# First task's up weights loaded and split at the end of the sequences' stage, and the last two sequences' scatters issued back to back

## The chip, the cores and the metric

The program runs on one core of one Trainium2 chip. The metric is the device time of one execution in microseconds. A core has five engines that run side by side and meet at semaphores: TensorE (PE; its weight load is listed as PEld), VectorE (DVE), ScalarE (ACT), GpSimd (POOL) and SyncE (SP, which only issues transfers here). ScalarE and GpSimd issue transfers too. A "q" behind an engine's name (SPq, POOLq) is its instruction queue: register loads, semaphore instructions, drains and the issue of transfers.

## The reference

Three stages follow each other. 32 images become 196 tokens each by a product of patches with a matrix, and 77 text tokens are put behind them, so that a sequence has L = 273 tokens of D = 192 channels. An attention block with a gated recurrence and an FFN is added to them. Then comes a layer of 8 experts of which each token takes two:

```python
flat = x.reshape(-1, Cc)
top_w, top_i = jax.lax.top_k(softmax(flat @ router_w.T), 2)
top_w = top_w / top_w.sum(-1, keepdims=True)
for e in range(E):
    w_e = jnp.sum(top_w * (top_i == e), axis=-1)[:, None]
    h = jax.nn.gelu(flat @ w1[e] + b1[e], approximate=False)
    out = out + w_e * (h @ w2[e] + b2[e])
```

All is float32. w1 is 192 x 768 and w2 is 768 x 192 for each expert.

## The kernel before, in words

There are three functions, `patches`, `sequences` and `experts`, each with one block: within a block every engine has its own program, and at a block's end each engine drains and all meet at a barrier before any begins the next one. `Memory` holds what lives across blocks.

`sequences` works on the 32 sequences as a pipeline: a period runs five stages, each for another sequence (f, a, b, t, o from young to old), and the first and last periods, in which some stages have no sequence, are written out. In the last stage a token's two destination rows in the DRAM tensor `dispatched` (`mem.xs`, 194 floats a row: the channels, the token's number and its weight) are known, and GpSimd's `scatter` (line 1185) sends the rows there by six indirect transfers, 3 chunks of 91 tokens times 2 experts. At the end of that period `arrived` makes GpSimd wait until these six have landed and frees the row buffer. The periods of the last two sequences (30 and 31) have only the stage o.

After the last period VectorE makes from the experts' counts the rows at which each expert's last task ends (`tail`, line 931) and the task table (lines 932 to 950): 53 tasks of T = 384 rows, each with its first row in `dispatched` and its expert. SyncE and ScalarE each store four blocks of padding rows (291 KB each) behind the experts' rows (lines 547 to 550 and 1120 to 1123), wait for them, and SyncE waits for the table as well. The block ends with its barrier; the drains and semaphores of it are listed under line 386.

`experts` takes the tasks in order. Two buffers (p = 0, 1) alternate. For a task:

- SyncE, `load_1` (lines 1516 to 1529): reads the row number and the expert number from the table, issues two loads of the task's rows (387 KB), three of the up weights (`task_w1`, 768 KB) and one of the bias (3 KB, out of `mem.b1` in SBUF). `load_2` (lines 1531 to 1535): the down weights and their bias.
- ScalarE, `split_w1` (lines 1598 to 1601): waits for weights and bias and copies the two halves of the weights to `task_w1_hi`, rounded to float32r; `rows_in` does the same with the transposed rows; `up` is the gelu over six groups of 128 hidden channels.
- VectorE, `split_w1` (lines 1548 to 1554): `task_w1_lo`, the remainder, for each half; `rows_in` the same for the rows; `rows_out` adds the down bias and multiplies by the token's weight.
- TensorE, `rows_in` (lines 1656 to 1662): six transposes of the rows; `up` (lines 1664 to 1675): six groups of five products into four PSUM banks in turn, the fifth group after the first one's gelu; `down` (lines 1677 to 1687): 36 products.
- GpSimd, `add` (line 1642): three indirect transfers that add the result to the output rows.

In each engine's program the order is written by hand. What goes ahead of the steady loop is, on SyncE, `load_1(0, 0)`, then the loop's first `load_1(1, 1)` and `load_2(0, 0)`; on ScalarE the following; on VectorE split, rows and weights of task 0, then of task 1.

```python
            split_w1(0, 0, 64)
            rows_in(0, 0)
            split_w1(1, 1, 64)
            up(0, 0)
            rows_in(1, 1)
```

Of the kernel before, what the change touches and what calls it, by code (L numbers as in the profile page):

```python
# [6 lines left out]
B, IMG, P16, CIN, D = 32, 224, 16, 3, 192  # L7
# [4 lines left out]
NCH = L // CH  # L12
# [4 lines left out]
E, F = 8, 768  # L17
# [66 lines left out]
class Memory:  # L84
# [3 lines left out]
    def __init__(self, nc, ctx):  # L88
# [15 lines left out]
        self.qkw = self.sb("qk_norm_w", [CH, 2, DH])  # L104
        self.temp, self.decay = self.sb("temperature", [CH, 1]), self.sb("decay", [CH, H])
        self.b1, self.ld_b1 = self.sb("expert_b1", [128, E, F // 128]), self.sem("expert_b1_loaded")
        self.h0 = nc.dram_tensor("tokens", (B + 2, L, D), f32, kind="Internal").ap()
        self.xs = nc.dram_tensor("dispatched", (E * CAP + T * (IDLE + 1), ROW), f32, kind="Internal").ap()

    def sb(self, name, shape, dt=f32):  # L110
        return self.ctx.enter_context(self.nc.sbuf_tensor(name, shape, dt))

    def sem(self, name):
        return self.ctx.enter_context(self.nc.semaphore(name))
# [257 lines left out]
def sequences(nc, mem, I, out):  # L372
# [13 lines left out]
    with ExitStack() as ctx:  # L386
# [127 lines left out]
        def _(sp):  # L514
# [36 lines left out]
            for b in range(2):  # L551
                sp.wait_ge(ld_h[b], 16 * (B // 2 + 1))
                sp.wait_ge(ld_hb[b], 16 * (B // 2 + 1))
            sp.wait_ge(st_pad, 16 * (IDLE + 2))
            sp.wait_ge(tails, 16 * (E // 2))
            sp.wait_ge(table_ready, 1)


        @block.vector
        def _(dve):  # L560
            V = nc.vector
# [388 lines left out]
            s(V.tensor_copy(table[:, 1, :], ej[:, :]))  # L950
            dve.sem_inc(table_ready, 1)


        @block.scalar
        def _(act):
# [164 lines left out]
            for e in range(1, E, 2):  # L1120
                r = act.value_load(tail[0:1, e:e + 1], min_val=0, max_val=E * CAP - T)
                nc.scalar.dma_start(mem.xs[bass.ds(r, T), :].rearrange("(p c) d -> p (c d)", c=TC),
                                    mem.pad[:, :, :].rearrange("p c d -> p (c d)")).then_inc(act_tails, 16)
            act.wait_ge(act_tails, 16 * (E // 2))


        @block.gpsimd
        def _(pool):
# [63 lines left out]
            def period(f, a, b, t, o):  # L1192
                if b:
                    root(b.n, 0, att_ss, att_rs)
                if t:
                    rank(t)
                if f and a:
                    waiter(pool, a.n)(xln_done)
                    norm(f.n)
                if t:  # L1200
                    numbers(t)
                if b:
                    root(b.n, 1, x1_ss, x1_rs)
                    residual(b)
                if o:
                    scatter(o)
                if f:
                    values(f.n)
                if o:
                    arrived(o.half, o.lane)  # L1210
            norm(0)
            pool.wait_ge(tables, 2)
            periods(pool, none, period)


# [256 lines left out]
def experts(nc, mem, I, out):  # L1472
# [12 lines left out]
    with ExitStack() as ctx:  # L1485
# [3 lines left out]
        xr = sb("task_rows", [128, 2, TC, KT + ROW])  # L1489
        w1, w2 = sb("task_w1", [128, 2, 2, F]), sb("task_w2", [128, 2, NM, D])  # L1490
        b1, b2 = sb("task_b1", [128, 2, NM]), sb("task_b2", [128, 2, D])

        w1s = [sb(f"task_w1_{n}", [128, 2, 2, F], f32r) for n in ("hi", "lo")]
        xts = [sb(f"task_x_t_{n}", [128, 2, T], f32r) for n in ("hi", "lo", "tail")]
# [3 lines left out]
        table = mem.table  # L1498
        ld_x, ld_1, ld_2 = ([sem(f"{n}{p}") for p in range(2)] for n in ("task_rows_loaded", "task_w1_loaded", "task_w2_loaded"))
        x_free, w1_free, b1_free, w2_free, y_free = (sem("task_rows_free"), sem("w1_free"), sem("b1_free"), sem("w2_free"),  # L1500
                                                     sem("task_out_free"))
        tr, xt_hi, xt_lo = sem("task_transposed"), sem("task_xt_hi"), sem("task_xt_lo")
        w1_hi, w1_lo = sem("task_w1_hi"), sem("task_w1_lo")
        l1, gelu, l2, y_add, y_done = sem("up_mm"), sem("gelu_done"), sem("down_mm"), sem("bias_added"), sem("task_out_done")
# [7 lines left out]
        def _(sp):  # L1512
            def expert_of(j):
                return sp.value_load(table[0:1, 1, bass.ds(j, 1)], min_val=0, max_val=E - 1)

            def load_1(j, p):
                row0 = sp.value_load(table[0:1, 0, bass.ds(j, 1)], min_val=0, max_val=E * CAP + IDLE * T)
                e = expert_of(j)
                sp.wait_ge(x_free, j + 1)
                rows = mem.xs[bass.ds(row0, T), :].rearrange("(c p) d -> p c d", c=TC)  # L1520
                sp.dma_start(xr[:, p, :, 0:D], rows[:, :, 0:D]).then_inc(ld_x[p], 16)  # L1521
                sp.dma_start(xr[:, p, :, D:], rows[:, :, 128:]).then_inc(ld_x[p], 16)  # L1522
                sp.wait_ge(w1_free, j + 1)
                w = I["ffn_w1"][bass.ds(e, 1), :, :].rearrange("o k n -> k (o n)")
# [6 lines left out]
            def load_2(j, p):  # L1531
# [3 lines left out]
                sp.dma_start(b2[:, p, :], I["ffn_b2"][bass.ds(e, 1), :].rearrange("o n -> (o n)").partition_broadcast(128)).then_inc(ld_2[p], 16)  # L1535
            sp.wait_ge(mem.ld_b1, 16 * E)
            load_1(0, 0)
            with sp.Fori(0, NPAIR) as i:
# [6 lines left out]
        def _(dve):  # L1545
# [21 lines left out]
            def rows_out(j, u, loads):  # L1567
# [9 lines left out]
                dve.sem_inc(w2_free, 1)  # L1577
            for j in range(2):
                split_w1(j, j)
                rows_in(j, j)  # L1580
                rows_read(j)

# [14 lines left out]
        def _(act):  # L1597
# [10 lines left out]
            def up(j, p):  # L1608
# [4 lines left out]
                act.sem_inc(b1_free, 1)  # L1613
            split_w1(0, 0, 64)
            rows_in(0, 0)
# [117 lines left out]
```

## Time and profile before

| | |
|---|---|
| runs | 2093.61, 2086.01, 2093.51 us; median 2093.51 |
| profiled execution, its own time | 2086.62 us |
| its span, first to last instruction | 2084.8 us |
| busy: PE, PEld | 1910.4 us (92%), 1654.3 us (79%) |
| busy: DVE, ACT, POOL | 1343.1 (64%), 1156.9 (55%), 761.6 us (37%) |
| mean granted TensorE clock | 0.961 |
| patches, sequences, tasks | to 224.0, to 1432.7, to 2084.8 us |

Times in the rows below are microseconds from the start of the span. A row of the timeline has start, duration, engine, line, operation, what it writes and reads, how many instructions are merged into it, and in brackets how long the engine had been idle before it and what ended that. Transfers are asynchronous: the row of a transfer shows its issue, and it lands later. The granted clock is in parts of TensorE's full 2.4 GHz; 0.5 is 1.2 GHz.

### The profile page before, as it was taken

The numbers are of one execution on the slowest core, as the hardware profiler recorded it, in microseconds if no ns is written. First come the engines' busy times: TensorE is split into PE (matmuls) and PEld (weight loads), VectorE is DVE, ScalarE is ACT, GpSimd is POOL, SyncE is SP. The second block draws the span as 40 slices with busy tenths as digits, with TensorE's granted clock in tenths as the row PEclk, the third lists the DMA queues.
The fourth block names the chain that finished last, engine by engine and source line by source line (L and its number), as shares of the span: only waits on it lengthen the run. The fifth ranks groups of instructions, "written<-read, shape, count | busy, mean of one in ns | idle before, by whom it ended". The sixth has DMA issues, their size and how long they took to land. (4 is left out here: it accounts for less than half of the span.)

```text
span 2084.8 us, 46700 instructions
## 1 busy us (share of the span) xinstructions
PE 1910.4 (92%) x15392; PEld 1654.3 (79%) x15392; DVE 1343.1 (64%) x4451; ACT 1156.9 (55%) x2670; POOL 761.6 (37%) x702
## 2 busy tenths in 40 slices
PE   3899489999999999999999999972999999999997
PEld 3897367777777777777777777752999999999997
DVE  4222458898989898989898989832444444444442
ACT  2554346666666666667676766622545454554542
POOL 4100011343444444444444444331344443444444
PEclk9999759999999999999999999985999999999999
DMA  9762300111101111111111111115777778787874
GB/s 251 160 133 61 75 9 18 30 33 29 33 29 33 29 33 29 33 29 33 29 33 29 33 29 33 33 31 158 176 180 185 188 181 192 172 198 175 189 183 91
DMA packets 207606, 187.47 MB, mean 90 GB/s; under 512 B 52532, under 2 KB 186648, under 8 KB 207448
## 3 DMA queue, kind: packets, MB, share of 16 engines
q1 hardware_dynamic: 174808, 155.91, 27.7%
q0 software_dynamic: 32112, 29.23, 9.5%
q10 hardware_dynamic: 576, 1.19, 0.2%
q14 instruction: 81, 0.66, 0.1%
q8 instruction: 29, 0.48, 0.1%
HBM read 140.31 MB, written 48.09 MB: 90 GB/s over the span
## 5 line engine op out<-in xcount | busy, mean ns | idle before, releaser
L1642 POOL DMA_INDIRECT out<-task_out,task_ids x159 | 266.6, 1677 | 386.6 <-DVE task_out L1575 330.4
L1684 PE MATMUL psum<-task_w,task_hidden 128*128 128x192 f32 x1908 | 318.9, 326 | 0.5 <-DVE task_out L1573 0.5
L1684 PEld LDWEIGHTS psum<-task_w,task_hidden 128*128 128x128 f32 x1908 | 308.9, 190 | 0.8 <-issue 0.8
L1185 POOL DMA_INDIRECT dispatched<-rows,dest x192 | 220.0, 1146 | 109.6 <-issue 58.0
L1351 PE MATMUL psum<-back_t,w 96*128 96x273 f32 x1024 | 249.1, 396 | 2.5 <-ACT back_t L1042 2.5
L1351 PEld LDWEIGHTS psum<-back_t,w 96*128 96x128 f32 x1024 | 194.4, 191 | 52.2 <-ACT qk L998 8.0
L1611 ACT ACTIVATE task_hidden<-psum,task_b 128x384 f32<-128x384 f32 x318 | 183.0, 579 | 82.2 <-PE psum L1673 81.4
L1601 ACT ACTIVATE task_w_hi<-task_w 128x768 fp32r<-128x768 f32 x106 | 83.8, 838 | 252.6 <-DMA task_b<-expert_b 252.6
L1148 POOL TENSOR_TENSOR v_ext<-v,gate_tmp 91x576 f32<-91x576 f32 x32 | 37.3, 1165 | 410.9 <-DVE gate_tmp L713 410.9
L352 PE MATMUL psum<-w_class,pixels_t 128*128 128x192 f32 (+1 forms) x840 | 143.7, 338 | 9.1 <-DVE pixels_t L255 9.0
L1573 DVE TENSOR_TENSOR task_out<-psum,task_b 128x192 f32<-128x192 f32 x159 | 56.9, 358 | 147.2 <-PE psum L1684 147.2
L1558 DVE TENSOR_TENSOR task_x_t_lo<-psum,task_x_t_hi 128x384 fp32r<-128x384 f32 x53 | 29.5, 558 | 189.5 <-ACT task_x_t_hi L1606 189.3
L352 PEld LDWEIGHTS psum<-w_class,pixels_t 128*128 128x128 f32 (+1 forms) x840 | 119.0, 166 | 22.9 <-issue 9.3
L745 DVE TENSOR_TENSOR scores<-psum,cst 91x546 f32<-91x546 f32 x192 | 129.5, 715 | 5.7 <-PE psum L1296 5.7
L1673 PE MATMUL psum<-task_x_t_hi,task_w_hi 128*128 128x384 f32 x318 | 115.4, 363 | 8.1 <-DVE task_x_t_tail L1561 8.1
L1551 DVE TENSOR_TENSOR task_w_lo<-task_w,task_w_hi 128x768 fp32r<-128x768 f32 x106 | 96.9, 955 | 35.0 <-ACT task_w_hi L1601 33.2
L1673 PE MATMUL psum<-task_x_t_lo,task_w_hi 128*128 128x384 f32 x318 | 107.8, 339 | 0.0
L1673 PE MATMUL psum<-task_x_t_hi,task_w_lo 128*128 128x384 f32 x318 | 107.8, 339 | 0.0
L1673 PE MATMUL psum<-task_x_t_tail,task_w_lo 128*128 128x384 f32 x318 | 107.4, 338 | 0.0
L1673 PE MATMUL psum<-task_x_t_tail,task_w_hi 128*128 128x384 f32 x318 | 107.2, 337 | 0.0
L1358 PE MATMUL psum<-w,ffn_hidden 128*91 128x192 f32 x512 | 104.1, 326 | 0.3
L250 DVE TENSOR_TENSOR emb<-psum,tok_bias 128x192 f32<-128x192 f32 (+1 forms) x56 | 19.9, 355 | 120.3 <-PE psum L352 102.3
(217 smaller groups left out, 4508.2 us busy)
## 6 DMA issues: line engine op xcount, KB each, us to landing
task_w<-in_ffn_w SPq DMA_DIRECT2D x53, 576.0 KB, 4.2
task_w<-in_ffn_w SPq DMA_DIRECT2D x53, 384.0 KB, 4.4
task_w<-in_ffn_w SPq DMA_DIRECT2D x106, 192.0 KB, 4.5
pixels<-in_x SPq DMA_DIRECT2D x28, 672.0 KB, 12.1
task_rows<-dispatched SPq DMA_DIRECT2D x53, 288.0 KB, 3.3
h<-tokens SPq DMA_DIRECT2D x34, 204.8 KB
h_again<-tokens SPq DMA_DIRECT2D x34, 204.8 KB
out<-h SPq DMA_DIRECT2D x32, 204.8 KB
```

What stands on the lines that cost most here:

```text
L352: last = nc.tensor.matmul(bank[r0:r1, 0:D], xt[:, u % 2, hh, c * 128 + r0:c * 128 + r1], wv[:, hh, rowclass[hh], col, c * D:(c + 1) * D], ...
L745: V.tensor_tensor(sm[:, q % 2, r:r + 2, :].rearrange("p r (g t) -> p r g t", g=GR), mem.psum[0:CH, SC[r]:SC[r] + 2, 0:GR * CW].rearrange(" ...
L1185: PO.indirect_dma_start(out=mem.xs, out_offset=bass.IndirectOffsetOnAxis(ap=di[:, t.lane, q, j:j + 1], axis=0), in_=row[:, t.lane, j, q, : ...
L1351: last = MM(bank[FB[m] + j][:, 0:L], w12[:, kk, j, m * 128:(m + 1) * 128], xb[:, kk, :], start=(kk == 0), stop=(kk == 1))
L1358: MM(bank[2 + q][0:CH, 0:D], hid[:, m, q * CH:(q + 1) * CH], w3[:, m, :], start=(m == 0), stop=(m == 3))
L1551: V.tensor_tensor(w1s[1][:, p, kk, :], w1[:, p, kk, :], w1s[0][:, p, kk, :].bitcast(f32), ALU.subtract).then_inc(w1_lo, 1)
L1573: V.tensor_tensor(ys[:, p, q, :], DOWN[q % 2][:, 0:D], b2[:, p, :], ALU.add).then_inc(y_add, 1)
L1601: nc.scalar.activation(w1s[0][:, p, kk, :], w1[:, p, kk, :], ACT.Copy).then_inc(w1_hi, 1)
L1611: nc.scalar.activation(hid[:, p, m, :], UP[m % 4][:, 0:T], ACT.Gelu, bias=b1[:, p, m:m + 1]).then_inc(gelu, 1)
L1642: nc.gpsimd.indirect_dma_start(out=out, out_offset=bass.IndirectOffsetOnAxis(ap=ids[:, u % 4, q:q + 1], axis=0), in_=ys[:, p, q, :], in_of ...
L1673: last = MM(UP[m % 4][:, 0:T], w1s[w][:, p, kk, m * 128:(m + 1) * 128], xts[x][:, p, :], start=(n == 0), stop=(n == len(parts) - 1))
L1684: last = MM(DOWN[q % 2][:, 0:D], hid[:, p, m, q * 128:(q + 1) * 128], w2[:, p, m, :], start=(m == 0), stop=(m == NM - 1))
```

## The change

The buffers of the up weights, their two split parts and the bias, with the semaphores that belong to them, move to `Memory`, so that they exist during the sequences' stage. In that stage's block SyncE, having issued its padding stores, reads the first task's expert from the table and loads its up weights and bias into buffer 0; ScalarE splits them once they have landed, VectorE takes the remainders. SyncE's wait for the bias loads of all experts moves there too. In the tasks' block the first task's weights are no longer loaded or split; `load_rows` is the part of `load_1` that loads the rows. On GpSimd the wait for the landing of a sequence's scatters is left out in periods that have no stage b, which are those of the last two sequences, and two waits for all scatters of either lane stand at the end of its program.

```diff
--- before.py
+++ after.py
@@ -103,6 +103,11 @@
         self.lnw = self.sb("norm_weights", [KD, 3, 2])
         self.qkw = self.sb("qk_norm_w", [CH, 2, DH])
         self.temp, self.decay = self.sb("temperature", [CH, 1]), self.sb("decay", [CH, H])
+        self.task_w1 = self.sb("task_w1", [128, 2, 2, F])
+        self.task_w1s = [self.sb(f"task_w1_{n}", [128, 2, 2, F], f32r) for n in ("hi", "lo")]
+        self.task_b1 = self.sb("task_b1", [128, 2, F // 128])
+        self.ld_1 = [self.sem(f"task_w1_loaded{p}") for p in range(2)]
+        self.w1_hi, self.w1_lo, self.w1_free = self.sem("task_w1_hi"), self.sem("task_w1_lo"), self.sem("w1_free")
         self.b1, self.ld_b1 = self.sb("expert_b1", [128, E, F // 128]), self.sem("expert_b1_loaded")
         self.h0 = nc.dram_tensor("tokens", (B + 2, L, D), f32, kind="Internal").ap()
         self.xs = nc.dram_tensor("dispatched", (E * CAP + T * (IDLE + 1), ROW), f32, kind="Internal").ap()
@@ -552,8 +557,15 @@
                 sp.wait_ge(ld_h[b], 16 * (B // 2 + 1))
                 sp.wait_ge(ld_hb[b], 16 * (B // 2 + 1))
             sp.wait_ge(st_pad, 16 * (IDLE + 2))
+            sp.wait_ge(mem.ld_b1, 16 * E)
+            sp.wait_ge(table_ready, 1)
+            e = sp.value_load(table[0:1, 1, 0:1], min_val=0, max_val=E - 1)
+            first_w1 = I["ffn_w1"][bass.ds(e, 1), :, :].rearrange("o k n -> k (o n)")
+            sp.dma_start(mem.task_w1[:, 0, 0, :], first_w1[0:128, :]).then_inc(mem.ld_1[0], 16)
+            for half in range(2):
+                sp.dma_start(mem.task_w1[half * 64:(half + 1) * 64, 0, 1, :], first_w1[128:D, :]).then_inc(mem.ld_1[0], 16)
+            sp.dma_start(mem.task_b1[:, 0], mem.b1[:, bass.ds(e, 1), :].rearrange("p o m -> p (o m)")).then_inc(mem.ld_1[0], 16)
             sp.wait_ge(tails, 16 * (E // 2))
-            sp.wait_ge(table_ready, 1)
 
 
         @block.vector
@@ -949,6 +961,12 @@
             s(V.tensor_scalar(ej[:, :], ej[:, :], float(E - 1), None, ALU.min))
             s(V.tensor_copy(table[:, 1, :], ej[:, :]))
             dve.sem_inc(table_ready, 1)
+            for kk in range(2):
+                dve.wait_ge(mem.w1_hi, kk + 1)
+                V.tensor_tensor(mem.task_w1s[1][:, 0, kk, :], mem.task_w1[:, 0, kk, :], mem.task_w1s[0][:, 0, kk, :].bitcast(f32),
+                                ALU.subtract).then_inc(mem.w1_lo, 1)
+            dve.wait_ge(mem.w1_lo, 2)
+            dve.sem_inc(mem.w1_free, 1)
 
 
         @block.scalar
@@ -1121,6 +1139,9 @@
                 r = act.value_load(tail[0:1, e:e + 1], min_val=0, max_val=E * CAP - T)
                 nc.scalar.dma_start(mem.xs[bass.ds(r, T), :].rearrange("(p c) d -> p (c d)", c=TC),
                                     mem.pad[:, :, :].rearrange("p c d -> p (c d)")).then_inc(act_tails, 16)
+            act.wait_ge(mem.ld_1[0], 64)
+            for kk in range(2):
+                A(mem.task_w1s[0][:, 0, kk, :], mem.task_w1[:, 0, kk, :], ACT.Copy).then_inc(mem.w1_hi, 1)
             act.wait_ge(act_tails, 16 * (E // 2))
 
 
@@ -1206,11 +1227,13 @@
                     scatter(o)
                 if f:
                     values(f.n)
-                if o:
+                if o and b:
                     arrived(o.half, o.lane)
             norm(0)
             pool.wait_ge(tables, 2)
             periods(pool, none, period)
+            for lane in range(2):
+                pool.wait_ge(sent[lane], (B // 2) * (16 * 2 * NCH))
 
 
         @block.tensor
@@ -1487,20 +1510,20 @@
         sb, sem, X, Y, c = mem.sb, mem.sem, mem.X, mem.Y, mem.c
         KT = D - 128
         xr = sb("task_rows", [128, 2, TC, KT + ROW])
-        w1, w2 = sb("task_w1", [128, 2, 2, F]), sb("task_w2", [128, 2, NM, D])
-        b1, b2 = sb("task_b1", [128, 2, NM]), sb("task_b2", [128, 2, D])
-
-        w1s = [sb(f"task_w1_{n}", [128, 2, 2, F], f32r) for n in ("hi", "lo")]
+        w1, w2 = mem.task_w1, sb("task_w2", [128, 2, NM, D])
+        b1, b2 = mem.task_b1, sb("task_b2", [128, 2, D])
+
+        w1s = mem.task_w1s
         xts = [sb(f"task_x_t_{n}", [128, 2, T], f32r) for n in ("hi", "lo", "tail")]
         hid = sb("task_hidden", [128, 2, NM, T])
         wt, ids = sb("task_weight", [128, 4, TC]), sb("task_ids", [128, 4, TC], i32)
         ys = sb("task_out", [128, 2, TC, D])
         table = mem.table
-        ld_x, ld_1, ld_2 = ([sem(f"{n}{p}") for p in range(2)] for n in ("task_rows_loaded", "task_w1_loaded", "task_w2_loaded"))
-        x_free, w1_free, b1_free, w2_free, y_free = (sem("task_rows_free"), sem("w1_free"), sem("b1_free"), sem("w2_free"),
-                                                     sem("task_out_free"))
+        ld_x, ld_2 = ([sem(f"{n}{p}") for p in range(2)] for n in ("task_rows_loaded", "task_w2_loaded"))
+        ld_1, w1_free = mem.ld_1, mem.w1_free
+        x_free, b1_free, w2_free, y_free = sem("task_rows_free"), sem("b1_free"), sem("w2_free"), sem("task_out_free")
         tr, xt_hi, xt_lo = sem("task_transposed"), sem("task_xt_hi"), sem("task_xt_lo")
-        w1_hi, w1_lo = sem("task_w1_hi"), sem("task_w1_lo")
+        w1_hi, w1_lo = mem.w1_hi, mem.w1_lo
         l1, gelu, l2, y_add, y_done = sem("up_mm"), sem("gelu_done"), sem("down_mm"), sem("bias_added"), sem("task_out_done")
         waited = sem("task_waits_apart")
         added = [sem(f"out_added{p}") for p in range(2)]
@@ -1513,13 +1536,16 @@
             def expert_of(j):
                 return sp.value_load(table[0:1, 1, bass.ds(j, 1)], min_val=0, max_val=E - 1)
 
-            def load_1(j, p):
+            def load_rows(j, p):
                 row0 = sp.value_load(table[0:1, 0, bass.ds(j, 1)], min_val=0, max_val=E * CAP + IDLE * T)
-                e = expert_of(j)
                 sp.wait_ge(x_free, j + 1)
                 rows = mem.xs[bass.ds(row0, T), :].rearrange("(c p) d -> p c d", c=TC)
                 sp.dma_start(xr[:, p, :, 0:D], rows[:, :, 0:D]).then_inc(ld_x[p], 16)
                 sp.dma_start(xr[:, p, :, D:], rows[:, :, 128:]).then_inc(ld_x[p], 16)
+
+            def load_1(j, p):
+                load_rows(j, p)
+                e = expert_of(j)
                 sp.wait_ge(w1_free, j + 1)
                 w = I["ffn_w1"][bass.ds(e, 1), :, :].rearrange("o k n -> k (o n)")
                 sp.dma_start(w1[:, p, 0, :], w[0:128, :]).then_inc(ld_1[p], 16)
@@ -1533,8 +1559,7 @@
                 sp.wait_ge(w2_free, j + 1)
                 sp.dma_start(w2[:, p], I["ffn_w2"][bass.ds(e, 1), :, :].rearrange("o (m p) n -> p (o m) n", p=128)).then_inc(ld_2[p], 16)
                 sp.dma_start(b2[:, p, :], I["ffn_b2"][bass.ds(e, 1), :].rearrange("o n -> (o n)").partition_broadcast(128)).then_inc(ld_2[p], 16)
-            sp.wait_ge(mem.ld_b1, 16 * E)
-            load_1(0, 0)
+            load_rows(0, 0)
             with sp.Fori(0, NPAIR) as i:
                 for p in range(2):
                     load_1(i * 2 + (p + 1), 1 - p)
@@ -1575,10 +1600,11 @@
                     V.tensor_scalar(ys[:, p, q, :], ys[:, p, q, :], wt[:, u % 4, q:q + 1], None, ALU.mult).then_inc(y_done, 1)
                 dve.wait_ge(y_done, j * TC + TC)
                 dve.sem_inc(w2_free, 1)
-            for j in range(2):
-                split_w1(j, j)
-                rows_in(j, j)
-                rows_read(j)
+            rows_in(0, 0)
+            rows_read(0)
+            split_w1(1, 1)
+            rows_in(1, 1)
+            rows_read(1)
 
             def task(j, u, half):
                 split_w1(j + 2, u % 2)
@@ -1611,7 +1637,6 @@
                     nc.scalar.activation(hid[:, p, m, :], UP[m % 4][:, 0:T], ACT.Gelu, bias=b1[:, p, m:m + 1]).then_inc(gelu, 1)
                 act.wait_ge(gelu, j * NM + NM)
                 act.sem_inc(b1_free, 1)
-            split_w1(0, 0, 64)
             rows_in(0, 0)
             split_w1(1, 1, 64)
             up(0, 0)
```

## Rows read from the trace of the kernel before

**Rows 1.** The page: the chain that ended last, by line (it runs from 1432.7 on).
```profile
PE psum L1684 14%; PE psum L1673 14%; PE psum L1661 1%; PE psum L1659 1%; POOL out L1642 0%; DMA task_b<-expert_b 0%; DMA out<-task_out,task_ids 0%; DVE task_w_lo L1551 0%; SPq L1527 0%; DVE task_x_t_tail L1561 0%; DVE task_x_t_lo L1558 0%; ACT task_w_hi L1601 0%; ACT task_x_t_hi L1606 0%; SPq L1521 0%; SPq L1522 0%
```

**Rows 2.** Windows of 25 us: busy time by engine, granted clock, DMA share, GB/s.
```profile
1460.00:1485.00 25.00, 25.00 (x155) 24.93 (x154) 10.48 (x24) 12.36 (x23) 10.10 (x6) 1.00 0.66 154
```

**Rows 3.** Line 386, end of the sequences' block: count, ns min/median/max, starts.
```profile
L386 DVEq DRAIN  x1: 24/24/24, 1413.9 to 1413.9; - x1
...
L386 POOLq DRAIN  x1: 5457/5457/5457, 1427.0 to 1427.0; - x1
```

**Rows 4.** Timeline, GpSimd, 1411 to 1426: start, duration, idle before it.
```profile
1411.90 0.95 POOL L1185 DMA_INDIRECT dispatched<-rows,dest  x1 [0.30 <-issue]
...
1418.25 0.96 POOL L1185 DMA_INDIRECT dispatched<-rows,dest  x1 [5.40 <-issue]
...
1424.56 0.95 POOL L1185 DMA_INDIRECT dispatched<-rows,dest  x1 [0.30 <-issue]
```

**Rows 5.** Line 1185, the scatter, whole span: time to landing.
```profile
DMA to landing us min/median/max: 2.3/2.4/5.3
```

**Rows 6.** Window 1415 to 1417: last two numbers are DMA share and GB/s.
```profile
1415.00:1417.00 2.00, 0.00 (x0) 0.00 (x0) 0.00 (x0) 0.00 (x0) 0.00 (x0) 0.50 1.02 369
```

**Rows 7.** Chain in order of time, around the first row loads: start, duration.
```profile
1433.33 0.27 SPq L1514
...
1433.89 0.04 SPq L1521
```

**Rows 8.** Timeline of all engines, 1434 to 1451.
```profile
1434.64 0.41 SPq L1522 DMA_DIRECT2D task_rows<-dispatched  x1
...
1437.12 0.53 SPq L1529 DMA_DIRECT2D task_b<-expert_b  x1
...
1438.10 0.85 PE L1661 MATMUL psum<-cst,task_rows 128*128 128x128 f32 x3
...
1441.15 1.58 ACT L1601 ACTIVATE task_w_hi<-task_w 128x768 fp32r<-128x768 f32 x2 [34.68 <-DMA task_b<-expert_b]
1442.02 1.83 DVE L1551 TENSOR_TENSOR task_w_lo<-task_w,task_w_hi 128x768 fp32r<-128x768 f32 x2 [28.31 <-ACT task_w_hi L1601]
1442.31 0.52 SPq L1529 DMA_DIRECT2D task_b<-expert_b  x1
...
1446.68 1.58 ACT L1601 ACTIVATE task_w_hi<-task_w 128x768 fp32r<-128x768 f32 x2 [3.20 <-DMA task_b<-expert_b]
...
1449.57 2.04 ACT L1611 ACTIVATE task_hidden<-psum,task_b 128x384 f32<-128x384 f32 x4
...
1450.83 0.33 PE L1673 MATMUL psum<-task_x_t_hi,task_w_hi 128*128 128x384 f32 x1
```

**Rows 9.** Chain in order of time, 1445 to 1474: TensorE's pieces.
```profile
1445.20 7.52 PE psum L1673 x30
...
1453.05 0.34 PE psum L1661 x3
...
1455.27 7.05 PE psum L1673 x30
...
1462.97 5.85 PE psum L1684 x36
1468.82 5.24 PE psum L1673 x30
```

**Rows 10.** SyncE's padding stores in the timeline, and its loads of their addresses (line 548).
```profile
1409.65 5.48 SPq L549 DMA_DIRECT2D dispatched<-idle_rows  x4
...
L548 SPq TENSOR_LOAD <-tail_row x4: 288/656/1122, 1408.6 to 1413.5; - x4
```

**Rows 11.** GpSimd's drains at the other blocks' ends: line 126 (patches), 1485 (tasks).
```profile
L126 POOLq DRAIN  x1: 41/41/41, 70.0 to 70.0; - x1
...
L1485 POOLq DRAIN  x1: 3852/3852/3852, 2080.7 to 2080.7; - x1
```

**Rows 12.** Window 1445 to 1450; the granted clock follows POOL's busy time.
```profile
1445.00:1450.00 5.00, 4.80 (x16) 4.80 (x17) 2.21 (x5) 3.29 (x4) 0.00 (x0) 0.53 1.02 284
```

## The prediction

> **What bounds the kernel now.** I read the chain of work that ended last first: it is almost wholly TensorE in the two product lines of the task stage [rows 1]. The windows of 25 us agree: from 1460 to 2060 all 24 stretches show TensorE busy for 25.00 of 25 [rows 2]. So whatever moves the start of that train moves the end by as much, and nothing inside it waits for a load. The change touches the start. There the chain turns from TensorE to other queues, so I read the stage's closing line, the timeline around it and the chain's small pieces.
>
> The sequences' block ends at a barrier. VectorE begins its closing drain at 1413.9, GpSimd only at 1427.0, and that drain lasts 5.457 us [rows 3]. So GpSimd alone decides when the next block begins (its drain ends at 1432.46). Before that it issues 12 row scatters, 6 for each of the last two sequences, with a 5.40 us hole after the sixth [rows 4]; between other scatters the hole is 0.30. The hole is a wait for landing: scatters land 2.4 us after their start in the median, 5.3 at most [rows 5], and the sixth, from 1411.90, falls into the stretch in which the padding stores fill the DMA engines (share 1.02, 369 GB/s) [rows 6]. 1411.90 plus 5.3 and about a microsecond of waking up gives the 1418.25 at which the seventh starts.
>
> In the task stage's block SyncE loads a row number and an expert number, issues the first task's two row loads and then its weights and bias [rows 7, 8]. TensorE's six transposes end at 1438.95, yet its first product is at 1445.20 [rows 8, 9]: ScalarE splits the weights first (from 1441.15, when the bias lands), VectorE follows until 1443.85, and only then come their passes over the transposed rows.
>
> **The change part by part.**
>
> (a) The wait after the sixth scatter goes. The seventh follows after 0.30, so the last six move up by 5.40 - 0.30 = **5.10 us**; the last starts at 1419.46 instead of 1424.56. The wait is moved to the end of GpSimd's program, where one for the last six stood already. Behind it stand the drain and the barrier. Landing 2.4 after the start gives 1421.9, the drain of 5.46 ends at 1427.3. The bounds of this term: 5.10 if landing and drain keep their sizes; with the slowest landing, 5.3, 2.9 less, so 2.2. The issue pitch does not stretch with busy DMA engines: the scatters up to 1412.85 had the usual 0.95 us while the stores ran [rows 4, 6]. I take 5.10, since the last scatter would start at 1419.46, after the sixth, queued beside the padding stores, had landed (before 1418.25), and near the end of the new weight load.
>
> (b) SyncE now issues the weight load of task 0 (three transfers and the bias) right behind its four padding stores, which it ends at 1409.65 + 5.48 = 1415.13 [rows 10]. One expert number is to be loaded first; such loads took 0.29 to 1.12 us there [rows 10], so it is ready for the weights at about 1416.3, issues the bias 2.07 later (before, from the end of the row issues, 1434.64 + 0.41, to 1437.12) at 1418.4, and that lands 4.03 us after its start as it did before (1437.12 to 1441.15) [rows 8]: 1422.4. ScalarE splits for 1.58, VectorE is 0.87 behind it and takes 1.83: done at 1425.1. GpSimd's drain covers that until 1427.3, 2.2 us of slack. So the moved load and both splits cost **0**. If the drain were gone, or weights came 2.2 us later, every further microsecond would be lost. The waits that SyncE and ScalarE gain (bias loads, task table, weights) hold up nothing but their own last waits on the padding stores, which the profile shows ended before GpSimd's drain began. The wait that VectorE gains has an empty queue behind it.
>
> (c) In the new block the rows of task 0 are asked for without an expert number ahead of them: 1433.89 - 1433.33 = **0.56 us** [rows 7]. So rows go out 5.66 earlier, and the transposes end at 1433.29.
>
> (d) No split stands between transposes and products. In the second task, whose weights were ready, the transposes end at 1453.39 and the products start at 1455.27, 1.88 later [rows 9]. At task 0 it is 1445.20 - 1438.95 = 6.25. The difference is **4.37 us**. Product one: 1445.20 - 5.10 - 0.56 - 4.37 = 1435.17, that is 10.03 earlier.
>
> (e) Something is given back, since task 1's weights do not move by 10.03. SyncE's queue moves by 5.66 plus the four issues that left it, from 1434.64 + 0.41 = 1435.05 to 1437.12 + 0.53 = 1437.65 [rows 8]: 2.60. The other expert load is only shifted. So task 1's bias is issued at 1442.31 - 8.26 = 1434.05. Landing: 4.03 as for task 0, whose situation (one rows load and one weight load in front) this now is, against 4.37 for task 1 before (1442.31 to 1446.68). ScalarE's split starts at 1438.08; split and the table load ahead of the first gelu take 2.89 (1446.68 to 1449.57), the gelu about 0.55 (four in 2.04, with the wake-up): 1441.5. TensorE's fifth group of products needs that bank; it came 5.63 after the first product (1450.83 against 1445.20) [rows 8, 9], now 1440.80. So TensorE waits there for **0.75 us**, where it did not wait before. Bounds: 0 (a landing a microsecond faster, for less is queued) and 1.1 (4.37).
>
> Everything later (rows and weights of task 2, down weights of task 0, the adds into the output) is paced by TensorE's own progress or moves by at least 8.26, which is covered: the first down products came 17.8 us after the first up product, their weights long loaded [rows 9].
>
> Sum: 5.10 + 0 + 0.56 + 4.37 - 0.75 = **9.3 us**. The profiled execution took 2086.62 us in all, 1.8 over its span of 2084.8: that gives 2077.3. The runs shown are at two levels, 2086.01 and 2093.51 to 2093.61, their median the upper; the profiled one is at the lower. Nothing in the change touches what separates them. From the median: 2093.51 - 9.3 = 2084.2.
>
> **A page against the trace.** The hole after the sixth scatter is 5.40 us, with the padding stores filling the engines [rows 4, 6]. The Trainium skill, DMA: Bandwidth & Descriptors, section Anatomy of one DMA, gives a scatter of this kind about 2.0 us plus bytes over 436 GB/s, for 70 KB an estimate of 2.2 us; by that the hole would be some 1.3 us and the sum 4.1 smaller, 5.2. The trace does not agree: 5.3 us at most.
>
> **Rivals.**
>
> R1, GpSimd's drain grows with what was issued unwaited. For: it is 0.041 us at the first block's end, which had no scatter, 5.457 after six at a time, 3.852 after three at a time [rows 3, 11]. A line through the last two has 0.535 per scatter; twelve would make 8.67, 3.2 more. Gain 6.1: 2087.4. Against: scatters had landed before either drain began.
>
> R2, the weights collide with the scatters. The page named above says, in Issuing engines are not separate DMA queues, that transfers of all queues run on the same 16 engines and interleave. The row with full engines has a scatter landing at 5.3 instead of 2.4 [rows 5, 6]. If the last one meets that in the new load, 2.9 are lost: gain 6.4, 2087.1. Against: the load is 0.77 MB, 2.1 us at 369 GB/s, and is over by about 1421.
>
> R3, the landing wait was never the hole (room in GpSimd's queue, say), so (a) brings nothing. Then the next block begins where it did and 4.2 remains: 2089.3. Against: the hole ends within a few tenths of the longest landing.
>
> R4, TensorE's clock gives more or takes all. The first two up stages take 7.52 and 7.05 us where a later one takes 5.24 [rows 9]: 4.1 us lost; in 1445 to 1450 the granted clock is 0.53, almost all of it the lower of the two levels, 1.2 GHz [rows 12]. If the new timing, with a break at the fifth group, keeps it at the low level longer, each up stage there costs up to 0.32 x 30 - 5.24 = 4.4 us more and a down stage of 36 products about 5.85 (twice 5.85). Slower than before it is from 9.3 us of such loss, two further stages at the low level; three would end 5 us above before, near 2099. For: the idle time before the stage is long in both. Against: before, the clock had risen by the end of that window. In the other direction it gives back up to 4.1: gain 13.4, 2080.1.
>
> **How the numbers follow.** Forecast (gain 8 to 11) 0.58; R1 0.14; R2 0.10; R3 0.05; R4 with more gain 0.08, R4 slower 0.03; 0.02 for the rest. A measurement of this kernel tells 0.5% (10.5 us) from no change, and its own runs are 7.5 us apart. At the upper level 9.3 is 0.44%, within; should the changed kernel's median fall at the lower (2077.3), it is 0.8%. I give the levels even chances. Faster by over 0.5%: forecast 0.58 x (0.5 + 0.5 x 0.2) = 0.35, R4 0.07, half of R1 and R2 about 0.10, all less a little for a range of medians that moves in company: 0.46. Slower 0.03, within 0.51. The range goes from the lower level with some clock gain (2074) to R3 at the upper level (2089.5).
>
> **What would show it.** The seventh scatter 0.3 after the sixth; GpSimd's drain begun at about 1422 and 5.5 long (8.7 would be R1, a start at 1425 R2); VectorE's first split over before the drain's end; transposes at 1431.8; first product near 1435.2, 1.9 after the transposes; a wait under 1.1 us ahead of the fifth group with ScalarE's table load before it. Wrong would be a barrier that waits for VectorE, or first two up stages far from 7.5 and 7.1.

## The result, and the profile after

| | before | changed |
|---|---|---|
| median of 20 runs, us | 2091.82 (2083.84 to 2096.17) | 2083.64 (2076.34 to 2088.01) |
| ratio | | 0.9963, 95% interval 0.9950 to 0.9976 |
| profiled execution, span | 2086.62, 2084.8 | 2079.40, 2077.6 |

The change is worth 0.37%, 7.7 us by the ratio: within 0.5%, as forecast, at 2083.64 us against 2084.2. The sum had 9.3. The page of the changed kernel still ends in TensorE's product lines (its columns are as in [rows 1]):

```profile
span 2077.6 us, 46700 instructions
...
PE 1909.0 (92%) x15392; PEld 1652.3 (80%) x15392; DVE 1342.7 (65%) x4451; ACT 1156.1 (56%) x2670; POOL 761.3 (37%) x702
...
PE psum L1709 14%; PE psum L1698 13%; PE psum L1684 1%; PE psum L1686 1%; POOL out L1667 0%; DMA out<-task_out,task_ids 0%; DMA task_rows<-dispatched 0%; DVE task_x_t_tail L1586 0%; ACT task_x_t_hi L1632 0%; DVE task_x_t_lo L1583 0%; SPq L1543 0%; SPq L1540 0%; DVE task_out L1598 0%; DVE task_out L1600 0%; DVEq L1614 0%
```

Much of the difference between single runs arises ahead of the changed stretch. So I count from S, the start of the first of the last 12 scatters: 1405.47 before, 1407.91 after; S+19.8 is 19.8 us behind it. From S to the end of the span it is 679.3 us before and **669.7** after, 9.6 less, while the 2.44 by which S is later have nothing to do with the boundary.

The end of the sequences' block in the changed kernel, by instruction (count, ns min/median/max, first and last start):

```profile
L391 SPq DRAIN  x1: 7/7/7, 1423.4 to 1423.4; - x1
...
L391 POOLq DRAIN  x1: 5457/5457/5457, 1427.7 to 1427.7; - x1
L391 DVEq DRAIN  x1: 24/24/24, 1430.1 to 1430.1; - x1
L391 SPq EVENT_SEMAPHORE  x1: 17/17/17, 1433.3 to 1433.3; - x1
```

GpSimd's drain lasts 5.457 us as in [rows 3], but starts at S+19.8. Before it was S+21.5; the sum had S+16.4. The barrier opens at S+25.39 instead of S+27.23: 1.84 gained of 5.10. The timeline around it (start, duration, idle before in brackets):

```profile
1414.34 0.96 POOL L1206 DMA_INDIRECT dispatched<-rows,dest  x1 [0.30 <-issue]
...
1415.60 0.97 POOL L1206 DMA_INDIRECT dispatched<-rows,dest  x1 [0.30 <-issue]
...
1421.43 0.53 SPq L567 DMA_DIRECT2D task_b<-expert_b  x1
1421.91 0.96 POOL L1206 DMA_INDIRECT dispatched<-rows,dest  x1 [0.30 <-issue]
1427.24 1.58 ACT L1144 ACTIVATE task_w_hi<-task_w 128x768 fp32r<-128x768 f32 x2 [18.32 <-DMA task_b<-expert_b]
1428.11 1.83 DVE L966 TENSOR_TENSOR task_w_lo<-task_w,task_w_hi 128x768 fp32r<-128x768 f32 x2 [11.95 <-ACT task_w_hi L1144]
1434.08 0.41 SPq L1543 DMA_DIRECT2D task_rows<-dispatched  x1
...
1438.06 0.85 PE L1686 MATMUL psum<-cst,task_rows 128*128 128x128 f32 x3
...
1439.69 0.53 SPq L1555 DMA_DIRECT2D task_b<-expert_b  x1
...
1440.67 0.69 PE L1698 MATMUL psum<-task_x_t_hi,task_w_hi 128*128 128x384 f32 x1 [1.76 <-DVE task_x_t_tail L1586]
...
1443.13 1.58 ACT L1627 ACTIVATE task_w_hi<-task_w 128x768 fp32r<-128x768 f32 x2 [3.31 <-DMA task_b<-expert_b]
...
1446.02 2.67 ACT L1637 ACTIVATE task_hidden<-psum,task_b 128x384 f32<-128x384 f32 x5
```

The seventh scatter follows the sixth after 0.30 and the last starts at S+14.0, as reckoned (answers [rows 4]). It is the landing that is late: for the ten scatters of this stretch from 1410.6 on, in us,

```profile
DMA to landing us min/median/max: 2.4/5.6/6.4
```

where [rows 5] have 2.4 as the median, and where the last scatter of before landed in 2.4. The windows show how busy the DMA engines are beside it (the last two columns are DMA share and GB/s). SyncE has issued its padding stores by 1417.62, but its wait for them ends only at 1423.2; the first task's weights are issued from 1419.22 and have landed by 1427.24:

```profile
1419.00:1421.00 2.00, 0.00 (x0) 0.00 (x0) 0.00 (x0) 0.00 (x0) 1.39 (x3) 0.50 1.07 317
1421.00:1423.00 2.00, 0.00 (x0) 0.00 (x0) 0.00 (x0) 0.00 (x0) 1.57 (x2) 0.50 0.78 192
1423.00:1425.00 2.00, 0.00 (x0) 0.00 (x0) 0.00 (x0) 0.00 (x0) 0.00 (x0) 0.50 1.03 248
```

The bias lands 5.81 us after its issue (1421.43 to 1427.24), not 4.03; ScalarE's and VectorE's splits end at 1429.94, which the drain (until 1433.2) covers by 3.2 us.

In the task stage the chain's TensorE pieces, which answer to [rows 9], and the windows of the granted clock (first number behind GpSimd's busy time):

```profile
1440.67 8.27 PE psum L1698 x30
...
1451.48 5.47 PE psum L1698 x30
...
1457.61 5.85 PE psum L1709 x36
1463.46 5.21 PE psum L1698 x30
```

```profile
1440.00:1445.00 5.00, 4.33 (x14) 4.33 (x14) 1.82 (x6) 1.86 (x3) 0.00 (x0) 0.50 0.81 244
1445.00:1450.00 5.00, 4.59 (x24) 4.32 (x23) 0.83 (x1) 4.48 (x8) 0.00 (x0) 0.82 0.84 233
1450.00:1455.00 5.00, 3.52 (x20) 3.52 (x21) 3.18 (x6) 3.77 (x7) 0.00 (x0) 1.00 0.55 153
```

The first product comes 6.97 us earlier than before, counted from S. The first up stage is 0.75 longer (8.27 against 7.52), since the clock stays at 1.2 GHz for 19 products (0.32 us from one to the next, 0.17 at full speed) instead of 13; the second is 1.58 shorter (5.47 against 7.05), since it does not fall back to that level. So the first down stage is 7.80 earlier. These 0.83 us together cannot be put down to the change: e4 and e7 below, in which no weight load moved and the first product is at S+39.5 and S+39.0, need 16.84 and 16.69 us from the first product to the first down stage, the changed kernel 16.94; the profile of the kernel before needs 17.77. A further 1.84 comes in small change over the 51 tasks after it: a task takes 11.713 us, before 11.750.

### The profile page after: what moved, and what is told of

It is laid out like the page before. It is cut to its first block and busy times, and to the rows that moved or that the text cites. A ratio compares the mean times of both kernels' runs of the same rounds, so it can differ in the third digit from the quotient of the medians.

```text
span 2077.6 us, 46700 instructions
## 1 busy us (share of the span) xinstructions
PE 1909.0 (92%) x15392; PEld 1652.3 (80%) x15392; DVE 1342.7 (65%) x4451; ACT 1156.1 (56%) x2670; POOL 761.3 (37%) x702
```

## Experiments

All times are from S. "+2.4" is the time from a scatter's start to its landing, "short" marks a drain of 0.05 us (an earlier one has done its work), "block end" is SyncE's barrier event, the last column is the span's end minus S. Other than those called timed or given with a median, each kernel here rests on one profile; two profiles of e5 differ by 0.5 in the last column.

| kernel | last scatter starts, lands | GpSimd's last drain starts | block end | first product | first down stage | S to end |
|---|---|---|---|---|---|---|
| before | 19.1, +2.4 | 21.5 | 27.23 | 39.73 | 57.50 | 679.3 |
| changed | 14.0, +5.5 | 19.8 | 25.39 | 32.76 | 49.70 | 669.7 |
| e1 wait only | 14.0, +2.5 | 16.6 | 22.29 | 34.47 | 50.64 | 672.5 |
| e2 weights only | 18.9, +3.1 | 22.4 | 27.96 | 35.48 | 52.17 | 672.2 |
| e3 weights after padding | 14.0, +2.6 | 16.9 | 23.78 | 31.26 | 49.56 | 669.6 |
| e4 buffers only | 18.9, +2.4 | 21.4 | 27.00 | 39.51 | 56.35 | 676.3 |
| e5 early drain | 14.0, +5.4 | 22.4 (short) | 22.64 | 30.06 | 48.06 | 667.9 |
| e6 and split late | 14.0, +5.1 | 22.1 (short) | 22.34 | 29.82 | 47.56 | 667.5 |
| e7 before, early drain | 19.2, +2.4 | 25.8 (short) | 26.02 | 38.99 | 55.68 | 677.5 |
| e8 all three | 14.0, +2.7 | 20.7 (short) | 20.95 | 28.36 | 44.99 | 665.1 |
| e9 gelu table early | 14.0, +2.4 | 20.7 (short) | 20.87 | 28.39 | 45.08 | 665.1 |

**e1, the wait alone.** The kernel before with

```diff
-                if o:
+                if o and b:
                     arrived(o.half, o.lane)
...
             periods(pool, none, period)
+            for lane in range(2):
+                pool.wait_ge(sent[lane], (B // 2) * (16 * 2 * NCH))
```

> The kernel before with the scatter wait moved to the end of GpSimd's program, weights still loaded in the task stage. All times from S, the start of the first of the last 12 scatters; in the kernel before the drain of GpSimd starts at S+21.5 and the first up product is at S+39.7, in the changed kernel S+19.8 and S+32.8. Theory 1 (in the changed kernel the last scatter landed 5.6 us after its start instead of 2.4 because the weight load fills the DMA engines): here it lands in 2.4, the drain starts at S+16.4, 5.1 earlier than before, first product S+34.6. Rival (twelve scatters in a row beside the padding stores pile up on GpSimd's own queue): it lands in 5.6 as well, drain at S+19.8, first product S+38.0.

Theory 1 holds to 0.2 us. Twelve scatters in a row beside the padding stores land no later than six (5.2 us at most, before 5.3). The trace has no landing for the last one; the wait for it is passed at 1419.8, so it needs at most 2.5 us (start at S+14.0, drain at S+16.6). The end of its block, by instruction:

```profile
L386 POOLq DRAIN  x1: 5457/5457/5457, 1420.0 to 1420.0; - x1
L386 SPq EVENT_SEMAPHORE  x1: 17/17/17, 1425.7 to 1425.7; - x1
```

**e2, the weights alone.** The changed kernel with `if o:` put back.

> The changed kernel with the wait after the sixth scatter put back. Both theories: drain of GpSimd starts at S+21.5 as in the kernel before; weights land long before it; the task stage's first product is 0.56 + 4.4 earlier than in the kernel before, S+34.8, and 2 us later than in the changed kernel. If the weight load delays the scatters even with the pause, the drain starts later than S+21.5.

The block ends 0.7 later than before: even with the pause the last scatter needs 3.1 us instead of 2.4, the drain starts 0.8 later. This is not the load, which has landed by 1422.85; in 1423 to 1425 the DMA share is 0.18. What is longer is the scatter's issue, 1.67 us instead of 0.96, and it lies beside the splits of the weights:

```profile
1423.73 1.83 DVE L966 TENSOR_TENSOR task_w_lo<-task_w,task_w_hi 128x768 fp32r<-128x768 f32 x2 [10.52 <-ACT task_w_hi L1144]
1423.85 1.67 POOL L1206 DMA_INDIRECT dispatched<-rows,dest  x1 [0.31 <-issue]
```

Both end at 1425.5, and from the end of its issue the scatter lands in 1.4 us, as before. Whether VectorE's work does it is argued, not shown: no run has this pause without the splits. The first product is at S+35.5, 0.7 behind the expectation, as the block's end is. e1 and e2 alone bring the first product forward by 5.26 and 4.25; together they would give 9.5, the changed kernel has 6.97. The parts spoil each other.

**e3, the same transfers in another order.** In SyncE's program

```diff
             sp.wait_ge(mem.ld_b1, 16 * E)
             sp.wait_ge(table_ready, 1)
+            sp.wait_ge(tails, 16 * (E // 2))
             e = sp.value_load(table[0:1, 1, 0:1], min_val=0, max_val=E - 1)
...
-            sp.wait_ge(tails, 16 * (E // 2))
```

> The changed kernel with SyncE issuing the first task's weights only when its padding stores have landed (S+13.9), two lines swapped. Theory 1: the weights reach the DMA engines about when the last scatter is issued (S+14.0), it lands in 3 to 4 us instead of 5.6, drain at S+17.5, over at S+23; the weights land at S+21 and VectorE ends its splits near S+23.7, so the block ends at about S+23.8 instead of S+25.4. Rival (the scatters' own pile-up): landing stays 5.6, drain at S+19.8, block end S+25.4 as in the changed kernel.

The wait for the padding stores ends at S+14.5. The last scatter lands in 2.6, and the block ends at S+23.78, now by VectorE, whose drain is the last to start:

```profile
L391 POOLq DRAIN  x1: 5457/5457/5457, 1424.5 to 1424.5; - x1
...
L391 DVEq DRAIN  x1: 24/24/24, 1431.2 to 1431.2; - x1
L391 SPq EVENT_SEMAPHORE  x1: 17/17/17, 1431.4 to 1431.4; - x1
```

So the collision of weights and scatters is shown from three sides (5.5 us beside the load, 2.5 without it, 2.6 with the load behind it). The block ends 1.6 earlier, the first product comes 1.5 earlier; that is given back by the clock, which falls to 1.2 GHz in the second up stage (7.03 us instead of 5.47). S to the end is the same, 669.6.

**e4, the buffers alone.** The kernel before with `task_w1`, its two parts and `task_b1` allocated in `Memory`, nothing else.

> The kernel before with the four buffers allocated among those that live across stages, no other change. In the four profiles of kernels with the moved weights a task takes 11.713 us, in the two without 11.750, 1.9 us over 51 tasks; and their pipeline of sequences empties 1.7 us later for the time at which the last full period's scatters start. Theory (the place of the buffers in SBUF does it): here 11.713 and 1.7 later. Rival (something else in the changed code does it, such as the order of SyncE's instructions): 11.750 and no delay. The stage boundary is as in the kernel before: GpSimd's drain at S+21.5, first product S+39.7.

The time per task is 11.713 here too, in the chain's pieces a step of 11.72 from one down stage to the next (before 11.75; means over 44 tasks 11.713 and 11.750):

```profile
1701.11 5.85 PE psum L1687 x36
...
1712.83 5.85 PE psum L1687 x36
```

So the place of the buffers in SBUF is worth 1.9 us of the 9.6. An up stage is 5.21 long instead of 5.25, a down stage 5.85 in both. Why is open. The delay where the pipeline empties does not follow the buffers: the last two distances between scatter starts are 24.9 and 26.2 in the kernel before and in e1, but also 24.9 and 26.3 in e6, which has the buffers moved, and 26.5 and 26.4 in e7, which has not. It goes with the clock: from 1370 to 1390 the granted clock is 0.73 and 0.76 per 10 us in the kernel before (24.9 and 26.2), 0.59 and 0.56 in the changed one (26.1 and 26.7). S to the end is 3.0 less here than in the kernel before; beyond the 1.9 that is 0.2 of the block's end and 0.9 in the first two up stages, where the clock did not fall back.

**e5, GpSimd's drain early.** The changed kernel with

```diff
             periods(pool, none, period)
+            pool.drain()
             for lane in range(2):
                 pool.wait_ge(sent[lane], (B // 2) * (16 * 2 * NCH))
```

> The changed kernel with a drain instruction in GpSimd's program right after its last scatter, ahead of the waits for landing. Theory A (the 5.46 us drain is work of GpSimd that follows any scatter and does not need its landing): it runs from S+15.0 to S+20.4 beside the landing, the drain at the block's end is then as short as at the end of the patches' block, 0.04 us, and the block ends when VectorE's splits do, at about S+22.3 instead of S+25.4: 3 us faster. Theory B (the drain costs 5.46 whenever it stands after scatters): two drains, the second again 5.46, block end between S+25.4 and S+26, no gain.

Theory A: the drain of the block's end is 0.05 us long, and the early one (taken up at 1419.4 while the scatters before it were still being issued) is over at 1435.3, S+22.1, 1.7 later than theory A had it (e7 and e8 say why). The block ends 2.75 us earlier than the changed kernel's:

```profile
L1235 POOLq DRAIN  x1: 15882/15882/15882, 1419.4 to 1419.4; - x1
...
L391 DVEq DRAIN  x1: 24/24/24, 1435.3 to 1435.3; - x1
...
L391 POOLq DRAIN  x1: 52/52/52, 1435.6 to 1435.6; - x1
L391 SPq EVENT_SEMAPHORE  x1: 17/17/17, 1435.8 to 1435.8; - x1
```

The same kernel, timed:

> The changed kernel with GpSimd's drain right behind its last scatter, timed. Its block ended 2.75 us earlier than the changed kernel's, and its first down product of task 0 stood at S+48.1 against 49.7 and 57.5 in the kernel before. With the shorter tasks (1.9 us) and 1.7 lost where the pipeline empties I expect 9.4 + 1.9 - 1.7 = 9.6 us less than before, 0.46%, against 8.2 for the changed kernel. The rival, that the early drain is a shift of the same wait, has 8.2.

2082.68 us in the median of 8, ratio to before 0.9956 (0.9937 to 0.9975), some 9.2 us; block end S+22.59, S to end 668.4. That is near the 9.6, but the interval does not part it from the rival's 8.2; the trace does, by the block's end. The 1.7 in that sum was no effect of the edits (e4).

**e7, the same drain in the kernel before.** One `pool.drain()` between the last scatter and its wait.

> The kernel before with one drain instruction between GpSimd's last scatter (starts S+19.1) and its wait for landing. Theory A (the drain takes 5.46 us from the end of the last issue): it ends at S+25.5 and the block at S+25.7, 1.5 earlier than before. Theory C (from e5, where the early drain ended 8.1 us after the last scatter's start, and from e1 and the kernel before, where the late one ended 8.0 and 7.9 after it): the drain ends 8.0 after the start whichever way, at S+27.1, and the block at S+27.3 as before; the early drain then only takes the landing off the path where landing is late.

The drain ends at 1427.7 + 10.40 = 1438.1, S+25.6, which is 5.4 us after the end of the last issue (S+20.2): theory A, and C is refuted. The block ends 1.2 us earlier than before, 0.3 less than reckoned.

```profile
L1211 POOLq DRAIN  x1: 10399/10399/10399, 1427.7 to 1427.7; - x1
```

In e5 it ended 7.2 after the last issue's end, so beside the weight load GpSimd is held up by another 1.7 us; e8 tests that.

**e6, the split late.** e5, with `split_w1(0, 0)` back at the head of ScalarE's and VectorE's programs of the task stage and out of the sequences'.

> As the run before, but the first task's weights are only loaded in the sequences' stage; ScalarE and VectorE split them at the beginning of the task stage, while the rows are on their way. Theory (the split hides under the rows' load and the transposes, and the block's end then waits only for the drain): block ends at S+22.3 instead of S+22.64, the splits take from S+22.5 to S+25.2, the transposes end at S+28.0, and the first product is at S+29.8 (e5: S+30.06). Rival (split and rows collide on ScalarE or VectorE): first product later than S+30.06.

Block end S+22.34, splits from S+22.4, transposes end S+28.05, first product S+29.82. So the first task's split never needed to be in the sequences' stage: once the weights are there, it fits under the load of the rows.

**e8, all three.** e6 with the order of e3.

> Three edits to the changed kernel together: GpSimd's drain right behind its last scatter, SyncE's weight load only after its padding stores have landed, the split of the first task's weights back in the task stage. Reckoned from S, the start of the first of the last 12 scatters, to the end of the span, which leaves out what varies ahead of it: 679.3 us in the kernel before, 669.7 in the changed one, 667.5 with the first and third edit. If the weight load is what holds GpSimd up (its early drain ended 6.9 to 7.2 us after the last issue's end beside the load, 5.5 in the kernel before with the same drain and no load), the drain now ends at S+20.4, the block at S+20.7 instead of S+22.3, the first product stands at S+28.2 and S to the end is 666.0. Timed: 679.3 - 666.0 = 13.3 less than before, 0.64%. Rival (the 1.5 us come from twelve scatters in a row): block end S+22.3, first product S+29.8, 667.5, 0.56%.

2075.76 us in the median of 7 against 2089.20, ratio **0.9930** (0.9904 to 0.9957), a clear gain over the kernel before; S to end 665.1, 4.6 less than the changed kernel. The block ends at S+20.95, 0.25 behind the expectation; what decides it is the early drain, which ends at 1433.7, 5.4 us after the end of the last issue as in e7. So what held GpSimd up in e5 and e6 was the load beside the last scatters; here it runs from 1428.5, beside the drain alone, and does not lengthen it. Of the 2.4 us less than e6, 1.4 are the block's end; the rest is the clock in the first two up stages (7.96 and 5.47, in e6 7.50 and 7.03):

```profile
L1226 POOLq DRAIN  x1: 14129/14129/14129, 1419.6 to 1419.6; - x1
...
L391 SPq DRAIN  x1: 368/368/368, 1431.0 to 1431.0; - x1
...
L391 POOLq DRAIN  x1: 52/52/52, 1434.0 to 1434.0; - x1
L391 SPq EVENT_SEMAPHORE  x1: 17/17/17, 1434.3 to 1434.3; - x1
```

**e9, the gelu table early.** e8 with a gelu of one column at the head of ScalarE's task program.

> The run before with one small gelu at the head of ScalarE's program of the task stage, so that the table load (1.28 us) no longer stands between the split of the second task's weights and the first gelu. If that chain is what TensorE waits for ahead of its fifth group (0.5 to 1.0 us extra between the 20th and 21st product in e1, e2, e3, e5), the extra is gone and the second up stage starts up to 0.9 earlier than in e8 for the same clock; the rival, that the gap is the clock changing level, keeps it. If a table load follows the copies again, nothing changes.

The first gelu starts 1.22 earlier (S+32.37 against S+33.59), the second up stage does not (S+38.95 against S+38.86). It could not show anything: in e8 TensorE ran at 1.2 GHz through 16 of the first 20 products, in the changed kernel through 19, and both came to the fifth group later than the gelu, without a wait. In e1, e2, e3 and e5 it did wait: the 21st product starts 0.04 us after the end of the first gelu in each of the four, 0.3 to 0.9 later than the 0.17 from one product to the next would have it. Whether the early table saves that is not tried at a clock where it would count.

## Why the prediction was right, and where not

The time and the side came out, in part by luck: one term was sized wrong, another was missing, the clock gave some, and these nearly cancelled.

- **(a), 5.10 predicted, 1.84 measured.** The failed step is "Landing 2.4 after the start gives 1421.9", taken because the last scatter would start "near the end of the new weight load". The load was not near its end: it was issued 0.6 later than reckoned, at S+11.3 to S+13.5, behind the last of the padding stores, and with the stores still under way kept the engines busy until about S+17.5. The scatter landed in 5.5 us, above the 5.3 that was the upper bound. This is R2, which had 0.10; it priced 2.9 of loss, 3.3 were lost. The drain itself kept its 5.457 us after twelve scatters, so R1 is out (and e7 shows that it follows the last issue, not the landing). R3 is out too: with the wait gone the hole is gone.
- The page cited for R2, the Trainium skill, DMA: Bandwidth & Descriptors, section Issuing engines are not separate DMA queues, says that all queues' transfers interleave on the same 16 engines. The trace agrees: 5.5 us beside the load, 2.5 without it; DMA share 1.07, 0.78 and 1.03 in the three windows. The 5.2 that the prediction works out from a landing of 2.2 us leaves out the microsecond of waking up in its own reading of the hole; with it the hole would be 2.3 and the sum 6.2.
- **(b), 0 and 0.** Right by luck. The weights landed at S+19.3, 2.4 later than reckoned (0.6 in the issue, 1.8 in the landing), more than the 2.2 of slack: the splits ended at S+22.0, where the drain was to end at S+21.8. They cost nothing since the drain, begun late, lasted until S+25.2. In e3, where the drain is early, the barrier does wait for VectorE.
- **(c), 0.56.** The transposes end 2.48 earlier, which is 1.84 + 0.64.
- **(d), 4.37 predicted, 4.49 measured** (6.25 from transposes to product before, 1.76 after).
- **(e), 0.75 predicted as a wait for the gelu.** The first up stage did lose 0.75, but by the clock: no wait. That the figures agree is chance. In the four kernels where TensorE got there in time, the wait was 0.3 to 0.9, by the chain that was named.
- **Missing: the buffers' place.** The sum priced their move at nothing, without a word. e4 has it at 1.9 us. The second up stage's 1.58 was named as R4's better side, in part. But with the 0.75 it makes 0.83 that e4 and e7 have too, without the moved load: it is time that this one profile of the kernel before had lost, not a gain of the change.
- 1.84 + 0.64 + 4.49 - 0.75 + 1.58 + 1.84 = 9.64, against 9.3. Without the clock's part it is 8.8, of which the parts that the prediction named, (a), (c) and (d), are 6.97, where it had 10.03. Of the twenty runs of either kernel none lies between 2088.4 and 2091.5 before, none between 2079.4 and 2082.2 after, but each side of the gap is 3 to 6 us wide: the "two levels" of three runs were wider than they looked, and the even chances for them about right (9 and 11 runs before, 8 and 12 after).

## What to carry to other kernels

At a block's end look for the engine whose drain starts last, and at what its last transfer shares the DMA engines with: a load that is moved there to be early can make the transfer late that everyone waits for; put behind the big stores it is still early enough, if its splits are left to the next block (e8; with them the barrier waited, e3). On GpSimd put a drain right behind the last scatter, ahead of the wait for landing, so that both run side by side. And compare such traces from an event just ahead of the edit, not from the span's start, when runs differ by more than the edit is worth.

## What was not expected of the hardware

- GpSimd's drain costs 5.457 us after scatters of this kind, to the nanosecond in six kernels, 3.852 at the end of the task stage, 0.041 at the end of a block with none [rows 11]. A second drain after it costs 0.05.
- Between the 12 profiles S lies from 1402.96 to 1413.35, a range of 10.4 us. Most of it is there by 420 us: the second group of six scatters starts between 417.97 and 426.55. It goes with the granted clock from 304 to 314: at 0.82 to 0.84 (three profiles) it starts at 418.0 to 418.3, at 0.69 to 0.72 (three) at 420.4 to 420.9, at 0.50 (six) at 423.9 to 426.6. e5 is 5.14 behind the kernel before there and 5.50 at 1354; its last 2.2 come where the pipeline empties (e4). So most of this spread goes with how soon TensorE's clock rises when the sequences' pipeline fills.
- A load of a register from SBUF took 0.27 us on SyncE in the task stage and 0.88 in the changed kernel while the DMA engines were full, which is over half of the 1.6 us from the end of its last padding store to the first weight issue.
- A scatter's issue takes 0.96 us also while the padding stores keep the DMA share at 1.0, but 1.67 beside the splits of e2; in the kernel before one took 1.88 from 669.54, with VectorE busy throughout and a DMA share of 0.09. So a longer issue here is no sign of full DMA engines.
